# GpSimd's scatters in the drain of an attention and expert kernel: their order, their spacing and one normalisation

## What was changed

GpSimd's rounds end with round 32. From there it goes by steps: in 20 of the steps 0 to 23 it scatters one part of the rows of group 5, 6 or 7 (BESIDE), once PE has finished that step's matmuls, and a result goes out beside it only in every fourth step; in the four steps between them it sends one result each. By step 23 eight results have been sent of the 22 made by then. From step 24 on it sends one result a step and two in every third. rstd of the last group is computed in step 6, and VectorE instead of GpSimd normalises that group's rows, in round 34. Rounds 34 and 36 hold two and one steps less, which puts the parts of the last tables three steps earlier (steps 16 to 24 instead of 19 to 27).

```diff
--- before.py
+++ after.py
@@ -84,7 +84,7 @@
 OPENING = ((-2, (0, 1)), (-1, (2,)))
 CA = NC // TH
 PAIRS = 4
-DRAIN_PAIRS = {32: 4, 33: 3, 34: 4, 35: 3, 36: 3, 37: 2}
+DRAIN_PAIRS = {32: 4, 33: 3, 34: 2, 35: 3, 36: 2, 37: 2}
 NEVER = 10 ** 6
 
 
@@ -133,8 +133,10 @@
 PLANNED = len(ROUND_OF)
 BEHIND = {1 + n: key for n, key in enumerate([(0, 4)] + [(1, part) for part in range(5)])}
 BEHIND.update({PLANNED // 2 + n: key for n, key in enumerate([(2, part) for part in range(5)] + [(3, part) for part in range(4)])})
-BESIDE = {5 + n: (NG - 2, n) for n in range(2 * GB)}
-BESIDE.update({17 + n: (NG - 1, n) for n in range(2 * GB)})
+BESIDE = {n: (NG - 3, 4 + n) for n in range(GB)}
+BESIDE.update({6 + n: (NG - 2, n) for n in range(2 * GB)})
+BESIDE.update({16 + n: (NG - 1, n) for n in range(2 * GB)})
+ROOT_AT = 6
 FIRST_SUB = min(PLAN, default=B)
 LAST_U = min(NHG * (FIRST_SUB - 1) + 1, NHG * B - 1)
 
@@ -164,6 +166,21 @@
 ZT_THROUGH = [sum(1 for i in STEPS[:m + 1] if rows_in(i)) for m in range(len(STEPS))]
 YO_THROUGH = [sum(1 for i in STEPS[:m + 1] if rows_out(i) is not None) for m in range(len(STEPS))]
 H_THROUGH = [sum(len(chunks(i)) for i in range(a + 1)) for a in range(NH2)]
+
+
+def send_plan():
+
+    plan, sent = {}, 0
+    for i in range(NH2 + TH):
+        most = (i % 4 == 1) if i in BESIDE else 1 if i <= max(BESIDE) else 1 + (i % 3 == 0)
+        made = max(i - TH + 1, 0)
+        n = made - sent if i == NH2 + TH - 1 else min(most, made - sent)
+        plan[i] = list(range(sent + TH, sent + TH + n))
+        sent += n
+    return plan
+
+
+SEND = send_plan()
 STEP_OF_ROWS = {q: m for m, i in enumerate(STEPS) for q in rows_in(i)}
 
 
@@ -1016,11 +1033,17 @@
                 if 0 <= F < NG - 1:
                     scatter(F, n, 2 * GB)
 
-            def beside(i):
+            def drain(i):
 
                 if i in BESIDE:
+                    pool.wait_ge(y_ready, STEP[i] + 1)
                     F, n = BESIDE[i]
                     scatter(F, n, 2 * GB)
+                if i == ROOT_AT:
+                    pool.wait_ge(ln2_step, at(NG - 1, 2, 2))
+                    rstd(mv2[:], rstd2[:], rstd2_done, NG - 1)
+                for n in SEND[i]:
+                    scatter_out(n)
 
             def queries(G, batches):
 
@@ -1075,14 +1098,8 @@
                 else:
                     if k == B:
                         behind_sums(k)
-                        for n in range(2, 2 * GB):
+                        for n in range(2, GB):
                             half(G - 3, n)
-                    elif k == B + 1:
-                        rows(G - 1)
-                for j in PLAN.get(k - 1, []) + (PLAN[k] if k == NR - 1 else []):
-                    if j % 2:
-                        scatter_out(j // 2)
-                        beside(j // 2)
 
             nc.gpsimd.memset(eps4[:], EPS)
             nc.gpsimd.memset(mhalf4[:], -0.5)
@@ -1109,12 +1126,10 @@
             normalise(z1, 1, mv1[:, 1], rstd1[:, 1], z1_done, rstd1_done)
             pool.wait_ge(prep_dve, 16)
             pool.wait_ge(o_free, 1)
-            for k in range(NR):
+            for k in range(B + 1):
                 round_(k)
-            for j in range(PLANNED, SUBS):
-                if j % 2:
-                    scatter_out(j // 2)
-                    beside(j // 2)
+            for i in range(NH2 + TH):
+                drain(i)
 
         @block.vector
         def _(dve):
@@ -1381,6 +1396,13 @@
                     dve.wait_ge(in_x[0], 16)
                     stats(stat1, mv1[:, 1], 1, ln1_step)
                 step(ks[1:2])
+                if k == B + 2:
+                    dve.wait_ge(rstd2_done, 2 * NG)
+                    dve.wait_ge(scat[(NG - 1) % 2], 16 * 2 * GB * ((NG - 1) // 2))
+                    for i in range(GB):
+                        ins = v.tensor_scalar(z2[:, (NG - 1) % 2, i, 0:D], batch_x(NG - 1, i), mv2[:, i, 0:1],
+                                              rstd2[:, 1, i:i + 1], ALU.subtract, ALU.mult)
+                    ins.then_inc(z2_done, 1)
                 step(ks[3:4])
                 if second and second[0] in taken:
                     taken[second[0]](second[1])
```

## The program it belongs to

```python
x = x + tanh(g_xattn[0]) * xattn(layernorm(x), ctx, ctx, Wq, bq, Wk, bk, Wv, bv, Wo, bo, mask)
x = x + tanh(g_ffn[0]) * ffn(layernorm(x), gate_w, gate_b, w1, b1, w2, b2)

def ffn(x):                      # T = 4096 tokens
    scores = x @ gate_w + gate_b
    topk_vals, topk_idx = top_k(scores, 2)
    topk_probs = softmax(topk_vals)
    combine_w = zeros((T, 8)).at[tok, topk_idx].add(topk_probs)
    h = relu(einsum('td,edf->etf', x, w1) + b1[:, None, :])   # f = 512
    y = einsum('etf,efd->etd', h, w2) + b2[:, None, :]
    return einsum('te,etd->td', combine_w, y)
```

## Where the time went without the edit

| | us |
|---|---|
| time, median of 3 | 443.31 |
| the profiled execution's own time | 442.96 |
| its span in the trace | 441.1 |
| TensorE (PE) busy | 387.1 (88%) |
| VectorE (DVE) busy | 291.9 (66%) |
| ScalarE (ACT) busy | 267.9 (61%) |
| GpSimd (POOL) busy | 259.6 (59%) |
| GpSimd's scatters of results, L1010, 71 in all | 68.1 |
| GpSimd's scatters of rows, L999, 64 in all | 64.4 |

### Its profile

One profiled execution on the slowest core, in us unless ns is written; L12 is line 12 of the kernel. 1 busy time (PEld: TensorE's weight loads), 2 busy tenths in 40 slices (PEclk: granted clock), 3 DMA queues, 4 the chain that ended last, 5 costly groups with the idle time before them and its releaser, 6 DMA issues.

```text
span 441.1 us, 12219 instructions
## 1 busy us (share of the span) xinstructions
PE 387.1 (88%) x4245; PEld 313.1 (71%) x4245; DVE 291.9 (66%) x1071; ACT 267.9 (61%) x828; POOL 259.6 (59%) x284
## 2 busy tenths in 40 slices
PE   3989999999999999999999989999905999999700
PEld 1557777787778777777777679999905999999700
DVE  4787887788888888887999867456601333333267
ACT  2477868787878788787868754434401444445345
POOL 5353546267698798796964443777775454545600
PEclk9999999999999999999999989999965999999955
DMA  3999999941000000000001494577216888987189
GB/s 82 235 285 412 413 411 366 208 88 40 22 20 14 31 11 26 27 10 25 20 16 32 145 285 137 184 232 210 103 52 193 285 271 246 289 285 220 38 274 304
DMA packets 47194, 72.20 MB, mean 164 GB/s; under 512 B 7973, under 2 KB 31661, under 8 KB 47133
## 3 DMA queue, kind: packets, MB, share of 16 engines
q1 hardware_dynamic: 42813, 62.44, 45.9%
q0 software_dynamic: 4320, 8.99, 5.8%
HBM read 41.94 MB, written 34.20 MB: 173 GB/s over the span
## 4 chain that ended last, share of the span: by engine, by line
PE 71%; DVE 10%; ACT 6%; POOL 5%; issue 4%; DMA 3%; SPq 1%; POOLq 0%; DVEq 0%; ACTq 0%
PE S L773 12%; PE S L653 7%; PE S L664 7%; PE T L755 6%; PE U L755 6%; PE O L685 6%; PE T L672 5%; PE O L693 5%; PE U L672 5%; ACT P L845 5%; POOL res L1010 2%; PE E L645 2%; PE S L779 2%; DVE X L1344 2%; POOL zs L999 2%
## 5 line engine op out<-in xcount | busy, mean ns | idle before, releaser
L845 ACT ACTIVATE P<-S,nmax 128x120 f32<-128x120 f32 x512 | 137.1, 411 | 41.7 <-DVE nmax L1143 41.7
L1010 POOL DMA_INDIRECT res<-yo,dpos x71 | 68.1, 959 | 48.2 <-DVE yo L1328 38.2
L999 POOL DMA_INDIRECT zs<-z,posu x64 | 64.4, 1007 | 46.3 <-PE O L693 25.6
L1143 DVE TENSOR_REDUCE nmax<-S 128x4 f32<-128x480 f32 x128 | 75.2, 650 | 20.0 <-PE S L664 15.5
L773 PEld LDWEIGHTS S<-wbuf,H 128*128 128x128 f32 x568 | 74.4, 194 | 3.4 <-issue 0.2
L773 PE MATMUL S<-wbuf,H 128*128 128x128 f32 x568 | 75.5, 277 | 0.0
L653 PE MATMUL S<-mb_r,I_r 128*128 128x480 f32 x128 | 63.7, 499 | 3.9 <-ACT P L845 2.6
L889 ACT ACTIVATE H<-T,wbuf 128x256 f32<-128x256 f32 (+1 forms) x82 | 31.7, 445 | 56.3 <-PE T L755 56.3
L960 POOL TENSOR_SCALAR z<-X,mv,rstd 128x128 f32<-128x128 f32 x60 | 47.3, 794 | 10.7 <-PE O L693 7.1
L889 ACT ACTIVATE H<-U,wbuf 128x256 f32<-128x256 f32 (+1 forms) x78 | 30.5, 449 | 37.2 <-PE U L755 37.1
L972 POOL TENSOR_SCALAR Kb<-Kt,hm 128x480 f32<-128x480 f32 x28 | 41.4, 1487 | 13.0 <-PE O L728 6.3
(11 more groups left out here) (173 smaller groups left out, 628.8 us busy)
## 6 DMA issues: line engine op xcount, KB each, us to landing
wbuf<-wpk SPq DMA_DIRECT2D x40, 578.0 KB, 5.0
zs<-zero SPq DMA_DIRECT2D x1, 17952.0 KB, 61.2
yg<-res SPq DMA_DIRECT2D x16, 256.0 KB, 3.7
zin<-zs SPq DMA_DIRECT2D x31, 132.0 KB, 3.8
wpk<-in_w SPq DMA_DIRECT2D x1, 2048.0 KB, 57.6
wpk<-in_w SPq DMA_DIRECT2D x8, 256.0 KB, 8.2
out<-X SPq DMA_DIRECT2D x16, 128.0 KB, 3.4
ctx_sb<-in_ctx SPq DMA_DIRECT2D x1, 1440.0 KB, 16.7
```

What stands on the lines that cost most here:

```text
L845: ins = nc.scalar.activation(P[:, n % 4, j, :], a[:, j * LK:(j + 1) * LK], ACT.Exp, bias=nmax[:, n % 4, j:j + 1])
L999: nc.gpsimd.indirect_dma_start(out=zs, out_offset=bass.IndirectOffsetOnAxis(ap=posu[:, F, k, i:i + 1], axis=0), in_=z2[:, F % 2, i, :], in ...
L1010: nc.gpsimd.indirect_dma_start(out=res, out_offset=bass.IndirectOffsetOnAxis(ap=dpos[:, n % NDP, h:h + 1], axis=0), in_=yo[:, n % NYO, h, ...
L1143: v.tensor_reduce(nmax[:, n % 4, :], Sb[n % NHG][:, 0:HG * LK].rearrange("p (j k) -> p j k", j=HG), AX_X, ALU.max, negate=True).then_inc(m ...
```

## Expected

TensorE was taken to bound the drain at 1.87 us a step, apart from its wait for tile 16's rows. From 443.3 us, less 17.8 for that wait plus 3.5 for new stalls, came 429.0 us; range 425.5 to 433.5.

## Measured

Run time went down by 2.9%.

The changed kernel takes 430.1 us (median of 10 runs, 428.47 to 433.1) against 442.44 us before (median of 10). The ratio is 0.9714, with a 95% interval from 0.9684 to 0.9745: 12.3 us faster. The profiled execution's span is 427.0 us, against 441.1.

The account below looks back on a forecast made before the run.

Parts of the forecast that it names:

- the hole: TensorE's wait before step 29 for rows of tile 16, 15.98 us plus 1.8 at half clock: 17.8 us, predicted to close.
- The two stalls: New TensorE waits in the drain from fewer steps in rounds 34 and 36, forecast to add 3.5 us together.
- the wait for the normalised rows: After step 8, TensorE waits about 1.4 us: norm's scale at 278.8 us, VectorE normalising about 0.9 us more.
- the wait for the ranks: After round 36's second step, TensorE waits about 2.1 us because the third step that hid 2.3 us is gone.
- The step that missed: GpSimd issues two scatters a step, 1.26 us each, delaying tile 16's rows; taking results out of its queue cures it.
- The data's way: Before step 29: the last scatter of rows follows step 23, 11 us ahead; the data need about 5.7 us.
- 5 us to spare: Margin claimed before step 29 between tile 16's rows arriving and TensorE needing them.
- The other side: Rival: DMA of weights and held-back results paces the last 40 steps; 446 us; chance of over 0.5% slower 0.03.
- The end: The stretch after 417 us, claimed to stay unchanged.

## Review

### Why the prediction was right, and which step of it missed

The main cause of the measured gain: before the change TensorE stood idle for 15.98 us in step 29 of the drain, the first that needs rows of tile 16, and then ran a step at half its clock (3.68 us instead of 1.87). The rows were late because the last scatter of rows into zs, which their load waits for, started at 330.5 us. After the change that scatter starts at 312.1 us, TensorE does not wait there at all, and 17.8 us are gained; two new stalls of 1.97 and 2.09 us are paid. The kernel went from 442.44 to 430.1 us.

**The sum.** Forecast were 429.0 us, from 443.3 less 17.8 us for the hole plus 3.5 for the stalls; 430.1 were measured. As a gain that is 14.3 us forecast and 12.3 measured between the medians of ten runs; the 443.3 was a median of three, 0.9 us above that of ten. The hole gave what it was said to give in the profiled executions, whose spans lie 14.1 us apart.

**The two stalls.** The forecast took the wait for the normalised rows as 1.4 us and the wait for the ranks as 2.1. They measured 1.97 and 2.09. For the first, 0.9 us had been reckoned from the norm's scale (rstd) to TensorE going on. In the trace of the kernel after the scale was there at 278.14 us and TensorE went on at 279.60, 1.46 us later, of which VectorE's normalising took 1.28:

```profile
278.18 1.28 DVE L1403 TENSOR_SCALAR z<-X,mv,rstd 128x128 f32<-128x128 f32 x4 [0.93 <-POOL rstd L972]
```

For the second, 2.3 us had been read as the time from a step's end to the ranks; they run from the start of its last matmul (292.86 to 295.17 us), and from its end it is 2.0. The price of both stalls was shown separately: with rounds 34 and 36 put back to their old length both waits shrink to 0.17 us or less, and the kernel took 425.12 us.

**The step that missed: why the hole was there.** The prediction put it down to GpSimd having two scatters a step to issue, results ahead of rows, and put its closing down to the results being taken out of that queue. That was one cause of two. When nothing was held back in the changed kernel, so that there were two scatters a step again, the last scatter of rows started at 318.5 us, still 12.0 us earlier than before, and the kernel took 432.04 us. With the rounds at their old length as well it took 432.87 us, with 5.17 us idle in step 29 instead of 15.98. The other cause was in the profile and not in the argument: at 269.3 us GpSimd stopped for 8.2 us, waiting for the last group's statistics, and then made rstd and normalised for 4.6 us, while scatters that were already due stood behind that in its queue:

```profile
277.52 0.19 POOL L953 TENSOR_TENSOR rstd<-mv,eps 128x4 f32<-128x4 f32 x1 [8.16 <-DVE mv L1135]
...
282.32 1.09 POOL L1010 DMA_INDIRECT res<-yo,dpos  x1 [0.18 <-issue]
```

These lines of GpSimd's timeline in the kernel before show it: from 282.32 us on it issued a scatter every 1.26 us without a break until the last one of rows, 38 further on. Moving the normalising alone behind step 6's scatters brought that last one to 322.2 us and the kernel to 436.85 us, from 443.19. The remaining 3.7 us between that and the order by steps (318.6 us) are near the 4.4 us of GpSimd's normalising, which VectorE now has (3.1 us), and one result fewer ahead (1.26 us); this split was only argued from durations.

So the two causes overlap, and they are not of the same weight. Holding results back with rows first, alone in the kernel before, left 0.94 us of the hole and a later stall of 1.46 us (426.95 us). The rest of the change alone, with the rounds at their old length, left 5.17 us. Both together, with those rounds, left none (425.12 us). The first part alone nearly suffices, although GpSimd still stands for 8.2 us in that kernel, and this is why a sum that credits the whole hole to it still came out.

**The data's way.** Forecast were 5.7 us from the last scatter of rows to the data and 5 us to spare. In four further kernels, each with a part of the change, in which TensorE waited in step 29, 5.5 to 5.9 us passed from the start of that scatter until TensorE went on, and 5.4 us in the kernel before. The 5 us to spare were there (10.6 us from the last scatter to step 29's transposes), but most of them came from the two stalls, which hold TensorE up ahead of step 29. With rounds 34 and 36 at their old length 6.75 us were left between the two, about 1 us to spare. The spare time was also reckoned for tile 16's rows only. With the held-back results and rows first alone in the kernel before, the last scatter started 1.7 us later than after the change (313.80 against 312.10 us) and TensorE came sooner, and there the rows of tile 17 were late as well: their load was issued at 319.28 us behind 578 KB of weights, took 5.39 us, and TensorE waited 1.46 us for it in step 31.

**The other side.** The way in which the kernel could have become slower was that DMA paces the last 40 steps. The DMA share rose only from 0.90 to 0.92 between 360 and 380 us, and TensorE was busy throughout (20.00 of 20 us). GpSimd made up its results in the time it had to spare.

**The end.** Forecast as unchanged, it took 1.0 us more, 25.8 us from TensorE's end. The same stretch took between 25.4 and 26.8 us in the profiled executions of the five other changed kernels, and 24.8 in the one of before. The loads of results landed in 4.4 us in the median and not in 3.7, and in 4.0 to 4.4 us in the five other changed kernels. Each of these is one execution, and why they differ was not tried; it stays open.

The Trainium skill bears on the reading of GpSimd's queue. The Trainium skill's page "Perfetto Trace Analysis", section "What "DMA-bound" means", names as one way of being DMA-bound that the issuing engine's track is solid with DMA slices, which are descriptor generation and not data movement. The trace of the kernel before agrees: from 325 to 335 us GpSimd showed 7.56 us of scatters in 10, one every 1.26 us, and the DMA share was 0.17. The same page of the Trainium skill, section "DMA Instruction — SWDGE (GPSIMD)", says that the recorded end of such an instruction is the end of descriptor generation and not of the movement. The trace agrees here too: the last scatter of rows in the kernel before is recorded with 0.95 us, and in the chain of waits 2.27 us pass from its start until it has landed.

### What to carry to other kernels

When an engine's queue is the limit, count from the last item back to the last point at which the engine stood still, and ask what was due then: a wait in the queue in front of work that is ready costs as much as the work itself. When a change does two things against one wait, take each away by itself before crediting either; here holding results back with rows first took 15.0 us off a wait of 15.98 us and the rest alone took 10.8 us, more in sum than there was. Compare such waits by when the data came and when the engine began to wait: with nothing held back the idle time was 0.77 or 5.17 us for the same last scatter, according to whether two stalls had held TensorE up ahead of it. And once the wait is gone, look at what else was rearranged to get rid of it: the two shortened rounds cost 4 to 5 us, and with them undone the kernel was faster by that much.

### What the runs showed of the hardware

The granted clock did not fall in every wait. In the drain the steps after idle times of up to 2.09 us took 1.87 to 1.93 us at a granted clock of 1.00 (2.4 GHz). After 5.17, 7.28 and 15.98 us the next step took 3.45, 3.68 and 3.68 us, close to twice as long, at a granted clock of 0.54, 0.50 and 0.50 (1.2 GHz). A hole of this kernel that is cut to two microseconds is thus worth more than its idle time. The length of the wait in front did not decide it alone: from 258 to 260 us, just ahead of the drain, the clock was 0.50 in the kernel after, where TensorE had just waited 0.77 and then 0.37 us, and in the kernel before it was 0.50 there too.

A load of 132 KB of rows took 2.21 us when it was the first after the hole (chain of waits, kernel before), and 5.39 us when a load of 578 KB had been issued 1.1 us ahead of it (held-back results and rows first alone in the kernel before).
